# Gated cross-attention and expert feed-forward: a reordered prelude, and the row maxima's transposes one unit later

## The chip, the cores and the metric

The kernel runs on one core of a Trainium2 chip. The core has a matrix engine (TensorE, PE in the rows; PEld is its loading of weights), a vector engine (VectorE, DVE), an activation engine (ScalarE, ACT), a general engine (GpSimd, POOL), and SyncE (SP), which here only issues transfers. The transfers run on the core's 16 DMA engines. The metric is the device time of one execution in microseconds; lower is better.

## The reference

For each of 32 samples, x is 128 by 128 and the memory ctx is 128 by 256, its left half the keys K, its right half the values V. There are 16 heads of width 8.

```python
x = x + tanh(g_xattn) * attention(ctx, layernorm(x), b, seq_len)
x = x + tanh(g_ffn)   * ffn(layernorm(x), wi, bi, wo, bo, lora_A, lora_B, gate_w, gate_b)
# attention: logits = (Q * 8**-0.5) @ K.T + b + MASK * (key >= seq_len); softmax over keys; @ V
# ffn: scores = softmax(x @ gate_w.T + gate_b); the two highest experts per token
#      out = sum_e gate_e * (relu(x @ wi.T + bi + x @ A_e.T @ B_e.T) @ wo.T + bo)
```

## The kernel before

**Precision by parts.** Q and K are split into three bf16 parts each, and a logit is the sum of six part products, laid out as rows of one contraction. This contraction lives in the tile `stack`: a row group of 8 partitions per head and half, six of them part products, row 6 the bias of the keys (left side ones), row 7 the row maximum of each query (other side ones). `stack` has four slots; a slot takes two pairs, a pair being two samples. The parts are made in `part` with the head index on the partitions' wrong side, so each pair is copied into its slot by six transfers of 128 KB (`pair_to_stack`, L362), split by which part they need: one after the first part is there (s_t1), three after the second (s_t2), two after the third (s_t3). Besides these a slot gets two transfers of ones (`fixed_rows`, L335 and L336), one of zeros where the maxima will stand (`clear_max`, L341), and one with the bias (`bias_to_stack`, L350).

**Bias.** GpSimd adds mask and b for all 32 samples and splits the sum into three bf16 parts (`bias_sum`, `bias_split`). The line for slot 0 is laid out by 12 small matmuls (`place_bias`) and copied by ScalarE (`copy_line`, L645); the lines of all later slots come by six small transfers that ScalarE issues (`later_lines`, L653). SyncE waits for these six in `bias_to_stack(1)`.

**Prelude.** Pairs 0 to 2 (LEAD = 3) are prepared by ScalarE and VectorE before the loop: K's permutation (`permute_k`, L661), x normalised (L1130), transposes (L860, L868), parts (L678, L1140, L686, L1145).

**Main loop.** Rounds q = 0 to 18. A round has two samples i and four units c each. In unit (i, c) TensorE makes 512 raw scores per query row for sample 2q+i (`sc1`, L903), VectorE takes their row maxima (`row_max`, L1177), and TensorE makes the scores again, transposed and with the maximum subtracted, for sample 2(q-2)+i (`sc2`, L909); ScalarE takes exp of those (L693) and TensorE multiplies by V, two units behind (L935). The maxima of round q-1 are split on GpSimd at the start of round q (`split_max`, L543 to L549), transposed by TensorE after unit (0, 1) (`transpose_max`, L921), copied by ScalarE (`copy_max`, L705), and sent to the stack by ScalarE's queue (`max_to_stack`, L710, 64 KB). `sc2` of round q+1 waits for that landing. Each round also prepares pair q+3: GpSimd permutes K and normalises x, TensorE transposes into `qk_t`, ScalarE makes the first part (L678), a float copy (L682) and the second part (L686), GpSimd the rests (L525, L530); SyncE copies to the stack, and in even rounds loads the next four samples of ctx (512 KB) and x (256 KB). In rounds 0 and 2 SyncE also writes the ones of slots 2 and 3, in round 9 it loads the weights. VectorE takes the statistics of samples 12 and up inside the loop (`stats_of`, L1090).

**Feed-forward.** After round 15 the loop drains, and eight groups of four samples pass through the experts.

Each engine executes its own instructions in the order of the program and waits on semaphores. SyncE issues its transfers in order too: one that waits holds back all behind it.

## Time and profile before

| | us |
|---|---|
| median of 2 runs | 308.85 (307.7 to 310.0) |
| the profiled execution | 308.43 |
| its span | 306.7 |
| TensorE busy, share of the span | 253.7, 83% |
| VectorE busy | 228.3, 74% |
| ScalarE busy | 166.9, 54% |
| GpSimd busy | 135.7, 44% |
| prelude and rounds 0 and 1 | 0 to 45.55 |
| rounds 2 to 14 | 45.55 to 154.09 |
| rest of the loop | 154.09 to about 177 |
| feed-forward | about 177 to 306.7 |

The span is the time from the first to the last instruction of the program; about 1.7 us of the profiled execution's time lie outside it. The boundaries of the rounds are the starts of the first `sc1` matmul of each. An engine's busy share is a mean over stages with different limits, so the stages are read one by one, and in each the waits of the engine that ends it.

### The profile page before, as it was taken

How to read it: one execution, taken by the hardware profiler on the slowest of the kernel's cores; microseconds unless marked ns; L12 is line 12 of the kernel's file. 1: busy time of each engine (PE TensorE's matmuls, PEld its weight loads, DVE VectorE, ACT ScalarE, POOL GpSimd, SP SyncE). 2: the span in 40 equal slices, each digit the busy share in tenths (PEclk: the TensorE clock that was granted, in tenths of full speed). 3: DMA queues.
4: the chain of work that ended last, by engine and by line, in shares of the span. 5: the costliest groups of instructions: out<-in, count | busy, mean ns of one | idle time of the engine just before them, and what ended most of it. 6: DMA issues, size and time to landing. Idle time of an engine off the chain costs nothing.

```text
span 306.7 us, 8176 instructions
## 1 busy us (share of the span) xinstructions
PE 253.7 (83%) x2946; PEld 176.1 (57%) x2946; DVE 228.3 (74%) x755; ACT 166.9 (54%) x340; POOL 135.7 (44%) x305
## 2 busy tenths in 40 slices
PE   0433739989877988999998859999999999999884
PEld 0221414545444544455554538788888889898764
DVE  4743847989878898888886786888888797877431
ACT  2422018878767887887878774445354444424220
POOL 4485373787776777742334120505050505304020
PEclk9999999999999999999999998999999999999999
DMA  4999996689865667594000000010101010101011
GB/s 127 226 200 178 228 190 165 125 160 218 188 173 110 158 132 170 100 195 114 11 11 11 4 0 2 0 34 2 35 2 34 0 37 0 35 2 34 0 36 34
DMA packets 51203, 26.70 MB, mean 87 GB/s; under 512 B 8244, under 2 KB 51036, under 8 KB 51164
## 3 DMA queue, kind: packets, MB, share of 16 engines
q1 hardware_dynamic: 48080, 25.06, 39.3%
q10 hardware_dynamic: 3084, 1.13, 1.7%
q8 instruction: 24, 0.39, 0.5%
q14 instruction: 15, 0.12, 0.1%
HBM read 7.25 MB, written 2.10 MB: 30 GB/s over the span
## 4 chain that ended last, share of the span: by engine, by line
PE 31%; issue 24%; POOL 16%; DVE 10%; DMA 10%; ACT 6%; ACTq 2%; SPq 0%; POOLq 0%; DVEq 0%
PE bank L989 8%; PE bank L903 6%; PE bank_max L1020 5%; PE bank L935 4%; DMA stack<-max_rows 4%; DVE negmax L1177 3%; DMA X<-in_x_dram 3%; POOL part L530 3%; DMA bias_line<-bias_part 3%; POOL x_part L562 2%; POOL rstd L558 2%; POOL base L574 2%; POOL rest L525 2%; POOL rstd L488 2%; ACT probs L693 1%
## 5 line engine op out<-in xcount | busy, mean ns | idle before, releaser
L1177 DVE TENSOR_REDUCE negmax<-bank 128x4 f32<-128x512 f32 x128 | 86.3, 681 | 19.5 <-PE bank L903 18.6
L693 ACT ACTIVATE probs<-bank 128x512 f32<-128x512 f32 x128 | 76.6, 605 | 31.9 <-PE bank L909 31.0
L903 PE MATMUL bank<-stack 64*128 64x128 bf16 x512 | 53.7, 232 | 15.4 <-DVE negmax L1177 8.7
L935 PE MATMUL bank<-probs,vpad 128*32 128x128 f32 x1024 | 54.8, 286 | 5.4 <-issue 3.1
L903 PEld LDWEIGHTS bank<-stack 64*128 64x128 bf16 x512 | 30.7, 99 | 41.5 <-issue 23.7
L989 PE MATMUL bank<-u_part,b_part 128*128 128x512 f32 x192 | 52.0, 399 | 0.1
L909 PE MATMUL bank<-stack 64*128 64x128 bf16 x512 | 51.3, 221 | 0.5 <-ACT probs L693 0.5
L751 ACT ACTIVATE h<-bank,bi_col 128x512 f32<-128x512 f32 x32 | 22.0, 688 | 45.5 <-PE bank L989 45.5
L989 PEld LDWEIGHTS bank<-u_part,b_part 128*128 128x128 f32 x192 | 35.4, 188 | 8.5 <-ACT h L751 0.5
L558 POOL TENSOR_TENSOR rstd<-veps,half_neg 128x4 f32<-128x4 f32 x8 | 8.1, 1016 | 60.8 <-DVE veps L1217 60.8
L935 PEld LDWEIGHTS bank<-probs,vpad 128*32 128x32 f32 x1024 | 20.7, 108 | 23.1 <-issue 12.4
L1020 PE MATMUL bank_max<-woT,hsum 128*128 128x128 f32 x256 | 30.7, 278 | 2.1 <-DVE hsum L1310 1.7
L1020 PEld LDWEIGHTS bank_max<-woT,hsum 128*128 128x128 f32 x256 | 29.2, 192 | 4.1 <-DVE hsum L1310 4.0
L1310 DVE SCALAR_TENSOR_TENSOR hsum<-bank,nbi_col,h 128x512 f32<-128x512 f32 x32 | 23.4, 744 | 10.6 <-PE bank L989 10.6
L909 PEld LDWEIGHTS bank<-stack 64*128 64x128 bf16 x512 | 28.9, 95 | 3.5 <-issue 2.2
L989 PE MATMUL bank<-x_part,wi_part 128*128 128x512 f32 x96 | 29.0, 410 | 0.7 <-DVE hsum L1310 0.7
L525 POOL TENSOR_TENSOR rest<-full,part 128x512 f32<-128x512 f32 x13 | 15.0, 1157 | 17.5 <-ACT full L682 17.5
L860 PE MATMUL bank<-ident,kperm 128*128 128x128 f32 x32 | 8.5, 354 | 15.6 <-ACT kperm L661 14.6
L530 POOL TENSOR_TENSOR part<-rest,part 128x512 bf16<-128x512 f32 x13 | 15.0, 1155 | 10.7 <-ACT part L686 10.7
L989 PEld LDWEIGHTS bank<-x_part,wi_part 128*128 128x128 f32 x96 | 16.7, 191 | 4.7 <-DVE hsum L1310 2.1
L562 POOL TENSOR_TENSOR x_part<-xT,x_part 128x512 fp32r<-128x512 f32 x8 | 10.3, 1282 | 17.7 <-ACT x_part L733 17.7
L719 ACT ACTIVATE xhat<-X,nmean,rstd 128x128 f32<-128x128 f32 x32 | 13.2, 483 | 7.1 <-DVE nmean L1221 6.9
(126 smaller groups left out, 409.6 us busy)
## 6 DMA issues: line engine op xcount, KB each, us to landing
stack<-part SPq DMA_DIRECT2D x96, 128.0 KB, 3.6
KV<-in_ctx_dram SPq DMA_DIRECT2D x7, 512.0 KB, 5.5
out_dram<-res SPq DMA_DIRECT2D x8, 256.0 KB, 2.3
X<-in_x_dram SPq DMA_DIRECT2D x7, 256.0 KB, 6.0
stack<-onesb SPq DMA_DIRECT2D x8, 128.0 KB, 6.3
stack<-zerosb SPq DMA_DIRECT2D x8, 128.0 KB, 4.7
stack<-bias_line SPq DMA_DIRECT2D x8, 128.0 KB, 4.3
stack<-max_rows ACTq DMA_DIRECT2D x16, 64.0 KB, 3.3
```

Source lines behind the costliest of these rows:

```text
L525: pool.tensor_tensor(halves(rest[:, p % 2, :]), halves(full[:, :]), pair_part(0, p), ALU.subtract).then_inc(s_rest, 1)
L530: pool.tensor_tensor(pair_part(2, p), halves(rest[:, p % 2, :]), pair_part(1, p), ALU.subtract).then_inc(s_t3, 1)
L562: pool.tensor_tensor(x_part[:, g % 2, 1, :], xT[:, g % 2, :], x_part[:, g % 2, 0, :], ALU.subtract).then_inc(s_x_lo, 1)
L693: act.activation(probs[:, i % 4, :], sc2[i % 2][:, :], ACT.Exp).then_inc(s_exp, 1)
L751: act.activation(h1[:, c, :], chunk_bank(i)[:, :], ACT.Relu, bias=bi_col[:, c:c + 1]).then_inc(s_h1, 1)
L903: mm = pe.matmul(sc1[i % 2][:, j * 128:(j + 1) * 128], stack[at, s, h0 + j, q0:q0 + 128], stack[at, s, h0 + j, 512 + q0:640 + q0], start=T ...
L909: mm = pe.matmul(sc2[k % 2][:, j * 128:(j + 1) * 128], stack[at, t, h0 + j, 512 + q0:640 + q0], stack[at, t, h0 + j, q0:q0 + 128], start=T ...
L935: mm = pe.matmul(o_acc[32 * j:32 * j + 32, c0:c0 + 128], v_window(n, UNITS2[c], j), probs[:, i % 4, j * 128:(j + 1) * 128], start=(c in (0 ...
L989: mm = pe.matmul(dst, w[a], v[b], start=(start and k == 0), stop=(closed or (stop and k == 2)), skip_group_check=closed)
L1020: mm = pe.matmul(bank_out[:, t * 128:(t + 1) * 128], hsum[:, c, t * 128:(t + 1) * 128], woT[:, c, :], start=(c == 0), stop=(c == FC - 1))
L1177: dve.tensor_reduce(negmax[:, p % 2, n % 2, u * G:(u + 1) * G], bank_cols(sc1[i % 2]), AX.X, ALU.max, negate=True).then_inc(s_max, 1)
L1310: dve.scalar_tensor_tensor(out=hsum[:, c, :], in0=chunk_bank(i)[:, :], scalar=nbi_col[:, c:c + 1], in1=h1[:, c, :], op0=ALU.max, op1=ALU.a ...
```

## The change

- The ctx of the first 12 samples is loaded as K alone (512 B per row), and V of these samples in two transfers behind the copies of pair 2.
- The ones of slot 0 are no longer transferred: VectorE and GpSimd each fill half of slot 0 with ones before the zeros are written to it. x and K of batch 2 and x of batch 3 are issued behind these zeros.
- Two slots' bias lines (LINES = 2) are made by matmuls and ScalarE copies. The six small transfers are for slots 2 to 7, are issued at the end of round 0, and SyncE waits for them in `bias_to_stack(2)`; the VectorE memset of the lines stands at the end of its prelude.
- For pairs 0 to 2 ScalarE issues two of the three s_t2 copies.
- The gates' loads stand later on ScalarE, the loads of `seq_col` and `b` first. On GpSimd `bias_sum` stands ahead of `power(0)`.
- VectorE takes no statistics in round 0, and those of samples 12 to 15 in round 1.
- In the loop the maxima are transposed after unit (0, 2) instead of (0, 1), and ScalarE copies them in unit (0, 3), between exp and the float copy, with the issue behind.
- In round 0 GpSimd makes pair 3's parts before it permutes K of pair 4.

```diff
+    LINES = 2
...
-        ZEROS = 5
+        ZEROS = 3
+        ONES_LINE = 5
...
+        def slot_words(s):
+
+            return stack[:, s, :, :].rearrange("p h c -> p (h c)").bitcast(F32)
+
+        def residues(i):
+
+            return [r for r in range(len(QPART)) if max(QPART[r], KPART[r]) == i]
+
+        def products(p, r):
+
+            s, t, c0 = (p // 2) % SLOTS, (p // 2) % 2, 256 * (p % 2)
+            dst = stack[r:r + STEP * (ROWS - 1) + 1:STEP, s, :, :].rearrange("p h (s c) -> p h s c", s=2)
+            first, step = QPART[r], PARTS + KPART[r] - QPART[r]
+            return dst[:, :, :, c0:c0 + 256], part[:, t, first:first + step + 1:step, c0:c0 + 256]
...
+            def load_k(k):
+                lo, hi = BATCHES[k]
+                sp.dma_start(KV[:, lo:hi, 0:D], ctx_t[:, lo:hi, 0:D]).then_inc(s_kv[k], 16)
+
+            def load_v(lo, hi):
+                sp.dma_start(KV[:, lo:hi, D:2 * D], ctx_t[:, lo:hi, D:2 * D]).then_inc(s_v[0 if lo == 0 else 1], 16)
...
-                if Q == 0:
-                    sp.wait_ge(s_line, 1)
-                if Q == 1:
+                if Q < LINES:
+                    sp.wait_ge(s_line, Q + 1)
+                if Q == LINES:
                     sp.wait_ge(s_lines, 16 * 2 * PARTS)
...
-                s, t, c0 = (p // 2) % SLOTS, (p // 2) % 2, 256 * (p % 2)
                 sp.wait_ge((s_t1, s_t2, s_t3)[i], p + 1)
-                for r in range(len(QPART)):
-                    if max(QPART[r], KPART[r]) == i:
-                        dst = stack[r:r + STEP * (ROWS - 1) + 1:STEP, s, :, :].rearrange("p h (s c) -> p h s c", s=2)
-                        first, step = QPART[r], PARTS + KPART[r] - QPART[r]
-                        sp.dma_start(dst[:, :, :, c0:c0 + 256], part[:, t, first:first + step + 1:step, c0:c0 + 256]
-                                     ).then_inc(s_stack[p % len(s_stack)], 16)
+                for r in residues(i)[0:1 if i == 1 and p < LEAD else None]:
+                    sp.dma_start(*products(p, r)).then_inc(s_stack[p % len(s_stack)], 16)
...
-            for k in range(3):
-                load_x(k)
-                load_kv(k)
+            load_x(0)
+            load_k(0)
+            load_x(1)
+            load_k(1)
+            sp.wait_ge(s_pool_const, ZEROS)
+            sp.wait_ge(s_ones, 2)
+            clear_max(0)
+            load_x(2)
+            load_k(2)
             load_x(3)
-            sp.wait_ge(s_pool_const, ZEROS)
-            fixed_rows(0)
-            clear_max(0)
             for i in range(PARTS):
                 pair_to_stack(0, i)
             bias_to_stack(0)
-            load_kv(3)
+            sp.wait_ge(s_pool_const, ONES_LINE)
+            fixed_rows(1)
+            load_k(3)
             for i in range(PARTS):
                 pair_to_stack(1, i)
-            fixed_rows(1)
             clear_max(1)
             bias_to_stack(1)
-            load_x(4)
             for i in range(PARTS):
                 pair_to_stack(2, i)
+            load_v(0, 4)
+            load_x(4)
+            load_v(4, 12)
...
+            pool.memset(zerosb[:, :].bitcast(F32), 0.0).then_inc(s_pool_const, 1)
+            pool.memset(slot_words(0)[:, 2048:4096], ONES).then_inc(s_ones, 1)
             pool.iota(key_id[:, :], pattern=[[1, S]], base=0, channel_multiplier=0,
                       allow_small_or_imprecise_dtypes=True).then_inc(s_pool_const, 1)
-            pool.memset(zerosb[:, :].bitcast(F32), 0.0).then_inc(s_pool_const, 1)
...
+                if n < 12:
+                    pool.wait_ge(s_v[0 if n < 4 else 1], 16)
+                else:
+                    pool.wait_ge(s_kv[batch_of(n)], 16)
...
             bias_places()
+            bias_sum()
             pool.wait_ge(s_pow, 1)
             power(0)
-            bias_sum()
+            bias_split()
             power(1)
-            bias_split()
             power(2)
...
+                if q == 0:
+                    first_rest(q + 3)
+                    third_part(q + 3)
...
-            act.dma_start(seq_row[:, :], seq_len.rearrange("b o -> o b").to_broadcast([128, B])).then_inc(s_seq, 16)
             act.dma_start(seq_col[:, :], seq_len).then_inc(s_col, 16)
             act.dma_start(b_rows[:, :], b.rearrange("(o k) -> o k", o=1).to_broadcast([B, S])).then_inc(s_b, 16)
-            act.dma_start(gates[:, 0:1], g_xattn.rearrange("(o k) -> o k", o=1).to_broadcast([128, 1])).then_inc(s_gates, 16)
-            act.dma_start(gates[:, 1:2], g_ffn.rearrange("(o k) -> o k", o=1).to_broadcast([128, 1])).then_inc(s_gates, 16)
-
-            def copy_line():
-
-                act.wait_ge(s_lineT, 1)
-                act.activation(bias_line[:, 0:512], bank[4][0:ROWS, :], ACT.Copy).then_inc(s_line, 1)
+            act.dma_start(seq_row[:, :], seq_len.rearrange("b o -> o b").to_broadcast([128, B])).then_inc(s_seq, 16)
+
+            def load_gates():
+                act.dma_start(gates[:, 0:1], g_xattn.rearrange("(o k) -> o k", o=1).to_broadcast([128, 1])).then_inc(s_gates, 16)
+                act.dma_start(gates[:, 1:2], g_ffn.rearrange("(o k) -> o k", o=1).to_broadcast([128, 1])).then_inc(s_gates, 16)
+
+            def share_of_copies(p):
+                act.wait_ge(s_t2, p + 1)
+                for r in residues(1)[1:]:
+                    act.dma_start(*products(p, r)).then_inc(s_stack[p % len(s_stack)], 16)
+
+            def copy_line(Q):
+
+                act.wait_ge(s_lineT, Q + 1)
+                act.activation(bias_line[:, 512 * Q:512 * Q + 512], bank[4 + 2 * Q][0:ROWS, :], ACT.Copy).then_inc(s_line, 1)
...
             second_part(0)
+            share_of_copies(0)
+            copy_line(0)
             first_part(1)
+            permute_k(2)
             second_part(1)
-            copy_line()
-            later_lines()
-            permute_k(2)
+            share_of_copies(1)
+            copy_line(1)
             first_part(2)
+            load_gates()
             second_part(2)
-            act.wait_ge(s_gates, 32)
-            act.activation(tanh_g[:, :], gates[:, :], ACT.Tanh).then_inc(s_tanh, 1)
+            share_of_copies(2)
...
-                            if c == 2 and 0 <= q - 1 < PAIRS:
-                                copy_max(q - 1)
                             if c == 2 and LEAD <= q + 3 < PAIRS:
                                 first_part(q + 3)
                             if c == 3 and 0 <= q - 1 < PAIRS:
-                                max_to_stack(q - 1)
+                                copy_max(q - 1)
                             if c == 3 and LEAD <= q + 3 < PAIRS:
                                 float_copy(q + 3)
+                            if c == 3 and 0 <= q - 1 < PAIRS:
+                                max_to_stack(q - 1)
                         else:
                             if c == 2 and LEAD <= q + 3 < PAIRS:
                                 second_part(q + 3)
+                        if (q, i, c) == (0, 1, 3):
+                            later_lines()
+                            act.wait_ge(s_gates, 32)
+                            act.activation(tanh_g[:, :], gates[:, :], ACT.Tanh).then_inc(s_tanh, 1)
...
+            def place_bias(Q):
+
+                if Q == 0:
+                    pe.wait_ge(s_bias, 7)
+                    pe.wait_ge(s_place, 3)
...
-                        if i == 0 and c == 1 and 0 <= q - 1 < PAIRS:
+                        if i == 0 and c == 2 and 0 <= q - 1 < PAIRS:
...
-            dve.memset(bias_line[:, 512:].bitcast(F32), 0.0).then_inc(s_blank, 1)
+            dve.memset(slot_words(0)[:, 0:2048], ONES).then_inc(s_ones, 1)
+            moments_of(0)
             dve.memset(max_part[:, :, :, :], 0.0).then_inc(s_dve_const, 1)
...
+            dve.memset(bias_line[:, 512 * LINES:].bitcast(F32), 0.0).then_inc(s_blank, 1)
...
+                        if q == 1:
+                            later = 12 + c
+                        if q >= 1 and later < B and (c == 2 if q % 2 == 0 else i == 0 and (q == 1 or c in (1, 2))):
```

SyncE's queue at the start of the program, before and after. These are its transfers in order; `part` are copies of pairs, `onesb` and `zerosb` the ones and zeros.

```order
L328 DMA X<-in_x_dram 128x4x128
L335 DMA stack<-onesb 16x8x512
L336 DMA stack<-onesb 16x8x512
L341 DMA stack<-zerosb 16x8x512
L362 DMA stack<-part 16x16x256 x6
L350 DMA stack<-bias_line 16x8x512
L324 DMA KV<-in_ctx_dram 128x4x256
L362 DMA stack<-part 16x16x256 x6
L335 DMA stack<-onesb 16x8x512
L336 DMA stack<-onesb 16x8x512
L341 DMA stack<-zerosb 16x8x512
L350 DMA stack<-bias_line 16x8x512
```

```order
L367 DMA stack<-zerosb 16x8x512
L354 DMA X<-in_x_dram 128x4x128
L343 DMA KV<-in_ctx_dram 128x4x128
L354 DMA X<-in_x_dram 128x4x128
L384 DMA stack<-part 16x16x256 x4
L376 DMA stack<-bias_line 16x8x512
L361 DMA stack<-onesb 16x8x512
L362 DMA stack<-onesb 16x8x512
L343 DMA KV<-in_ctx_dram 128x4x128
L384 DMA stack<-part 16x16x256 x4
L367 DMA stack<-zerosb 16x8x512
L376 DMA stack<-bias_line 16x8x512
```

Slot 0's ones are gone from the queue, the copies of a pair are four instead of six, and the line of slot 1 follows pair 1 at once.

ScalarE from the second part of pair 1 on, up to the first maxima, before and after.

```order
L686 ACTIVATE part<-rest 128x2x256
L645 ACTIVATE bias_line<-bank 16x512
L653 DMA bias_line<-bias_part 1x28x128 x6
L661 ACTIVATE kperm<-KV 128x128 x2
L678 ACTIVATE part<-bank 128x2x256
L686 ACTIVATE part<-rest 128x2x256
L766 ACTIVATE tanh_g<-gates 128x2
L678 ACTIVATE part<-bank 128x2x256
L682 ACTIVATE full<-bank 128x512
L686 ACTIVATE part<-rest 128x2x256
L705 ACTIVATE max_rows<-bank_max 128x256
```

```order
L727 ACTIVATE part<-rest 128x2x256
L681 DMA stack<-part 16x16x256 x2
L686 ACTIVATE bias_line<-bank 16x512
L719 ACTIVATE part<-bank 128x2x256
L675 DMA gates<-in_g_xattn_dram 128x1
L676 DMA gates<-in_g_ffn_dram 128x1
L727 ACTIVATE part<-rest 128x2x256
L681 DMA stack<-part 16x16x256 x2
L719 ACTIVATE part<-bank 128x2x256
L723 ACTIVATE full<-bank 128x512
L727 ACTIVATE part<-rest 128x2x256
L694 DMA bias_line<-bias_part 1x24x128 x6
```

The six small transfers moved from ahead of pair 2 to behind pair 3, where round 1's copies stand behind them.

ScalarE in a round of the loop, from the third exp on, before and after.

```order
L705 ACTIVATE max_rows<-bank_max 128x256
L678 ACTIVATE part<-bank 128x2x256
L693 ACTIVATE probs<-bank 128x512
L710 DMA stack<-max_rows 16x8x256
L682 ACTIVATE full<-bank 128x512
```

```order
L719 ACTIVATE part<-bank 128x2x256
L734 ACTIVATE probs<-bank 128x512
L746 ACTIVATE max_rows<-bank_max 128x256
L723 ACTIVATE full<-bank 128x512
L751 DMA stack<-max_rows 16x8x256
```

The copy of the maxima moved behind one exp and one first part, and their transfer behind the float copy.

## Rows read from the trace of the kernel before

**Rows 1.** Stretches of the loop: us, busy per engine, clock, DMA share, GB/s.
```profile
20.66:34.29 13.63, 5.61 (x37) 3.22 (x37) 7.04 (x14) 3.04 (x6) 5.80 (x39) 1.00 1.14 186
34.29:45.55 11.26, 5.87 (x38) 3.34 (x39) 6.90 (x16) 2.21 (x4) 8.26 (x21) 1.00 1.14 215
45.55:54.01 8.46, 8.14 (x120) 4.28 (x120) 6.43 (x14) 6.51 (x13) 3.06 (x6) 1.00 0.64 159
...
78.40:88.74 10.34, 7.38 (x143) 4.03 (x139) 7.75 (x25) 6.66 (x15) 8.12 (x20) 1.00 0.74 193
88.74:96.55 7.81, 7.31 (x138) 4.01 (x139) 7.09 (x23) 6.68 (x14) 4.35 (x11) 1.00 0.63 127
...
105.44:113.81 8.37, 7.38 (x138) 4.03 (x139) 7.79 (x24) 6.69 (x14) 5.88 (x15) 1.00 0.67 135
```

**Rows 2.** The chain that ended last, in time: start us, us, what.
```profile
17.93 7.75 DMA bias_line<-bias_part
25.69 0.56 SPq L350
...
26.30 4.75 DMA X<-in_x_dram
...
37.98 7.32 DMA stack<-max_rows
```

**Rows 3.** Timeline, VectorE in prelude and round 0: start us, us, instruction, idle before.
```profile
1.22 1.55 DVE L1148 MEMSET bias_line<- 16x1792 f32 x1 [1.22 <-PEq L1441]
...
24.09 2.08 DVE L1177 TENSOR_REDUCE negmax<-bank 128x4 f32<-128x512 f32 x3
31.07 0.29 DVE L1090 BATCH_NORM_STATS2 stats<-X 128x6 f32<-128x128 f32 x1 [4.90 <-DMA X<-in_x_dram]
```

**Rows 4.** Timeline, ScalarE's queue in the prelude.
```profile
14.76 3.94 ACTq L653 DMA_DIRECT2D bias_line<-bias_part  x5
```

**Rows 5.** Timeline, GpSimd in the prelude.
```profile
6.98 0.71 POOL L455 TENSOR_SCALAR mask_rows<-key_id,seq_colf 32x128 f32<-32x128 f32 x1
```

**Rows 6.** Timeline, SyncE's queue around the starts of rounds 2 and 6.
```profile
45.80 0.62 SPq L324 DMA_DIRECT2D KV<-in_ctx_dram  x1
46.47 0.55 SPq L328 DMA_DIRECT2D X<-in_x_dram  x1
...
81.35 0.63 SPq L324 DMA_DIRECT2D KV<-in_ctx_dram  x1
82.02 0.54 SPq L328 DMA_DIRECT2D X<-in_x_dram  x1
```

**Rows 7.** Transfers: KB each, us to landing; issues at 46.5, 82.0 and 108.9.
```profile
X<-in_x_dram SPq DMA_DIRECT2D x1, 256.0 KB, 5.4
...
X<-in_x_dram SPq DMA_DIRECT2D x1, 256.0 KB, 6.2
...
stack<-max_rows ACTq DMA_DIRECT2D x1, 64.0 KB, 4.6
```

**Rows 8.** The tile of the maxima's rows: all its transfers to landing.
```profile
DMA to landing us min/median/max: 2.0/3.3/7.3
```

**Rows 9.** Timeline, TensorE: waits in rounds 4, 6, 7, 10 and 13.
```profile
64.73 0.28 PE L921 MATMUL bank_max<-identb,max_part 128*128 128x128 bf16 x2 [1.05 <-POOL max_part L549]
...
88.74 0.21 PE L903 MATMUL bank<-stack 64*128 64x128 bf16 x1 [1.56 <-DMA stack<-max_rows]
...
116.36 0.28 PE L921 MATMUL bank_max<-identb,max_part 128*128 128x128 bf16 x2 [0.74 <-POOL max_part L549]
...
139.71 0.28 PE L921 MATMUL bank_max<-identb,max_part 128*128 128x128 bf16 x2 [0.38 <-POOL max_part L549]
```

**Rows 10.** Timeline, ScalarE and its queue in rounds 7 and 9.
```profile
92.22 0.54 ACTq L710 DMA_DIRECT2D stack<-max_rows  x1
92.39 0.62 ACT L693 ACTIVATE probs<-bank 128x512 f32<-128x512 f32 x1
...
108.92 0.55 ACTq L710 DMA_DIRECT2D stack<-max_rows  x1
```

37 lines of the change are left out of this document (17 added, 20 removed).

## The prediction

> **What bounds the kernel now.** I read the stretches by round first, then the chain that ended last, then the timelines at the chain's long pieces, then the transfers' times to landing. The last 130 us (feed-forward) contain nothing that is edited, so everything is decided ahead of 154 us. There, rounds 0 and 1 take 13.63 and 11.26 us for work that takes 7.81 us in a good round such as 7, although they hold less of it; the DMA share in them is 1.14 at 186 and 215 GB/s [rows 1]. So up to 45.55 us the transfers are full. The chain names three pieces [rows 2]: the six small bias transfers (the last issued at 17.93, landed 7.75 later), the load of x for samples 12 to 15, which SyncE could issue only at 26.30, behind the bias of slot 1, and the first maxima's rows (issued 37.98, landed 7.32 later). Round 2 starts 0.25 us after that landing. The late x hits VectorE, which has the statistics of sample 12 in the middle of round 0: idle 4.90 us [rows 3].
>
> From round 2 on two things lengthen rounds. In rounds 4, 6 and 8 TensorE waits 1.05 us each for GpSimd's split of the maxima, in 10 and 13 0.74 and 0.38: five waits, 4.27 us [rows 9]. And round 6 ends 1.56 us late because the maxima's rows land late [rows 9]: its 10.34 us [rows 1] are the longest of all.
>
> One fact about the transfers carries most of what follows. The maxima's rows are on ScalarE's queue and yet take 2.0 to 7.3 us [rows 8]: 7.32 while SyncE's queue is full, and in round 9, behind a transfer of zeros, 4.6 [rows 7]. In round 6 they land at 88.5, just behind x (82.02 + 6.2 = 88.2) [rows 6, 7, 9]. I read this as first come, first served over both queues.
>
> **A rule against that reading.** The Trainium skill's page "DMA: Bandwidth & Descriptors", section "Queues, rings and completion order", says that each DMA engine goes round-robin between the queues packet by packet. By it a 64 KB transfer on the otherwise empty ScalarE queue would never wait for a backlog of SyncE's. The trace does not agree (7.32 us). What it would mean is rival 1.
>
> **Term 1: start of round 2.** *VectorE.* The statistics leave round 0, so the 4.90 us go. But its first maximum hardly comes earlier than 24.09 [rows 3]: `bias_sum` now stands before `power(0)` on GpSimd (0.71 for its largest piece [rows 5], some 0.8 in all on the path to the first x hat), place_bias and the line's copy stand in front of pair 1's first part, and the memset that took 1.55 for 1792 columns [rows 3] takes about 1.3 for 1536 at the end of the prelude. Against it ScalarE no longer issues 3.94 us of small transfers [rows 4] ahead of pair 2. I take the first maximum at 23.9, eight of about 0.69 (2.08 for three [rows 3]) to 29.6, round 1 with four statistics to 38. *Issue of the first maxima's rows.* In round 0 ScalarE ends pair 3's second part at about 28.7; the six small transfers (3.94/5 = 0.79 each [rows 4]) hold it until 33.5; first part, copy and issue follow: 35.2 against 37.98. *Landing.* It waits for the queue. Two transfers of ones are gone and two copies of each pair are issued beside SyncE, so the first bias line lands at about 16.5 and not just before 20.66. From there, before, 13.63 x 186 + 11.26 x 215 = 4.96 MB landed by 45.55 [rows 1]. Now K of samples 8 to 11 needs 0.26 MB less, slot 2's bias 0.13 less, V of samples 0 to 11 0.79 more: 5.36 MB, which is 24.9 us at 215 GB/s and 26.8 at 200. So 41.4 to 43.3; I take 42.3 for the start of round 2: **-3.2 us**. Bounds: 38.3, when VectorE ends round 1 (-7.2), and 44 (-1.5). So of 4.90 us of stall removed, some is left in the full queue, and VectorE waits for the maxima's rows.
>
> The slot 0 memsets on VectorE and GpSimd I cost at nothing: the memset of 1.55 us that they replace on VectorE lies beside the first x load, and 2048 columns at that rate are 1.8. The gates' loads and the second `place_bias` lie in ScalarE's and TensorE's idle time there.
>
> **Term 2: what moves to round 2.** The small transfers, issued from 28.8 to 33.5 behind SyncE's backlog, land at about 41. SyncE waits for them before slot 2's bias, and behind that stand the six copies of pair 4 and the loads of ctx and x for samples 16 on. Eight issues at 0.62 to 0.65 [rows 6] put the latter at 45.7 and 46.3, 4 us into round 2 instead of 0.25 and 0.9. The second maxima's rows, issued about 5.6 us into round 2, are then behind x, which lands 5.4 after its issue [rows 7]: 51.7, and round 2 takes 10 us instead of 8.46 [rows 1]. If SyncE is released 2 us earlier, nothing happens. Bounds 0 and +1.8, and some for rounds 3 and 4, where ones and zeros queue ahead: **+1.2**.
>
> **Term 3: GpSimd's waits.** One unit later (a little over 1 us) the split is done in every round, so all 4.27 us of waiting go. But a round also ends with a landing. Rounds 6 and 8 end by it already, their transfers behind ctx loads, so their 2.10 buy nothing. Of round 4's 1.05 I count half, of round 10's nothing (the weights' loads stand ahead of the later issue), of round 13's all 0.38: **-0.9**. Bounds 0 and -4.3.
>
> **Term 4: the later issue.** In round 7, without a GpSimd wait, the maxima's rows are issued at 92.22, 3.48 after the start at 88.74 [rows 9, 10]. Now exp of unit 3 (92.39, 0.62 [rows 10]) runs ahead of the copy (0.38): issue at about 93.5, 4.75 after the start. That is 1.27 later, behind one more copy of 128 KB. Where there is slack it is free: round 7 has about 1.0, rounds 3, 5 and 14 1 to 2. Round 9 has none: 108.92 + 4.6 = 113.5 and the next round starts at 113.81 [rows 1, 7, 10]. Rounds 11 and 12 are like it. If the landing is set by what is ahead in the queue, a later issue costs only the 128 KB (0.6); if by its issue, all 1.27. I take 0.8, 0.8 and 0.6 for these three, and 1.2 together for 3, 5, 7, 8 and 10: **+3.4**. Bounds 0 and +6.
>
> **Sum.** -3.2 + 1.2 - 0.9 + 3.4 = +0.5 us on the profiled execution's 308.43: 308.9, and as the median before stands 0.4 above that execution, I say **309.0**. Feed-forward adds nothing.
>
> **Rivals.**
>
> 1. *The maxima's rows don't wait for SyncE's backlog.* Then round 2 starts at 38.3 (-7.2), every round issues at 4.75 and lands within 3 us, all 4.27 of GpSimd's waits come back and round 6's 1.56 too: 308.4 - 13 = 295.4. Against it: 7.32, and 88.5 behind 88.2. Chance 0.04. This is what the Trainium skill's page named above would lead to.
>
> 2. *The queue matters, but less than I count*: term 1 -5.2, term 2 0, term 3 -2, term 4 +1, together -6.2 and more, since a fuller prelude leaves less backlog: 301 to 302.5. For it: round 14 and rounds 3 and 5 have slack. Chance 0.13.
>
> 3. *The later issue drags a round of loads with it (slower).* Once the issue falls behind the loads of ctx and x also in rounds 2 and 4, each becomes like round 6 (10.34), +1.8 and +1.6; with term 4 at 1.27 for rounds 9, 11 and 12 and 0.6 for five others (+6.8), term 1 at -2.5, term 3 at -0.9: -2.5 + 3.4 + 6.8 - 0.9 = +6.8, 315.2. It decides as soon as rounds 2 to 14 take over 9.4 us more against a gain of 3.2. Chance 0.12.
>
> 4. *The prelude gives nothing* because the same bytes must pass (start of round 2 at 45), and the rest as I have it: 311.5. Chance 0.11.
>
> My own forecast, 304 to 313, has 0.60. The chances by 2% (about what a measurement of this kernel can tell from no change; 302.7 and 315.0): faster 0.17, same 0.71, slower 0.12. The range that leaves out rival 1 and the ends of 2 and 3 is 302 to 315.
>
> **What would show it.** Start of round 2 (its first scores on TensorE): 42.3; VectorE with no wait for x in round 0 over 1 us; the first maxima's rows issued at 35 and landing 6 to 7 us later; the small bias transfers landing near 41 with SyncE waiting for them. In the loop: no wait of TensorE for the split; issues of the maxima's rows 4.7 to 4.8 after a round's start; waits of TensorE for their landing in rounds 2, 6, 8, 9, 11 and 12. Wrong would be: landings within 3 us under a full queue, or rounds 9, 11 and 12 no longer than before.

## The result, and the profile after

| | before | after |
|---|---|---|
| median of the runs on one chip, us | 307.61 (10 runs, 304.82 to 310.84) | 318.56 (11 runs, 312.20 to 328.18) |
| ratio, with its 95% interval | | 1.0228 [1.0161, 1.0294] |
| profiled execution / span, us | 308.43 / 306.7 | 323.59 / 321.9 |
| mean granted clock of the profiled execution | 0.994 | 0.939 |

The change makes the kernel slower: the interval lies above 1, though not all of it above 1.02. The ratio leaves disturbed runs out and rests on four of the twelve executions of after, so it lies below the quotient of the medians (1.036); on 307.61 it is 314.6 us, 5.6 above my 309.0 and inside the range of 302 to 315 by 0.4. The runs of after reach a mean clock of 0.926 to 0.977 and spread over 16 us; that spread is itself part of what has to be explained. The execution that is taken apart here is one of the long ones, 323.59 us, 9 us above those 314.6: its shares are those of this execution.

Stretches of after, first round 1, then rounds 2 to 4, 7, 9, 11, 12 and 14, then the rest of the loop and the feed-forward (columns as in [rows 1]: us, busy of PE, PEld, DVE, ACT, POOL, clock, DMA share, GB/s):

```profile
29.27:43.13 13.86, 5.85 (x38) 3.10 (x39) 7.36 (x18) 2.08 (x5) 10.88 (x26) 1.00 1.17 231
43.13:53.10 9.97, 7.70 (x121) 4.50 (x121) 6.40 (x14) 6.45 (x13) 4.23 (x9) 1.00 0.85 198
53.10:63.40 10.30, 7.29 (x138) 4.11 (x139) 7.26 (x23) 6.71 (x14) 6.89 (x16) 1.00 0.75 128
63.40:72.94 9.54, 8.64 (x139) 4.70 (x140) 7.93 (x24) 7.00 (x14) 4.80 (x11) 0.82 0.66 171
...
91.37:100.50 9.13, 8.61 (x139) 4.62 (x140) 7.46 (x23) 6.89 (x14) 3.84 (x10) 0.81 0.49 97
...
109.55:118.06 8.51, 7.30 (x138) 4.11 (x139) 7.25 (x23) 6.71 (x14) 5.71 (x15) 1.00 0.68 133
...
126.54:137.30 10.76, 7.28 (x138) 4.11 (x139) 6.69 (x18) 6.69 (x14) 6.81 (x19) 0.93 0.72 123
137.30:147.22 9.92, 9.34 (x140) 4.99 (x140) 6.72 (x18) 6.99 (x14) 2.36 (x6) 0.73 0.52 105
...
156.09:164.63 8.54, 7.36 (x144) 4.25 (x140) 6.59 (x19) 6.71 (x16) 2.96 (x9) 1.00 0.04 10
164.63:190.00 25.37, 23.19 (x313) 13.48 (x310) 16.14 (x79) 16.93 (x39) 7.21 (x21) 0.81 0.03 8
190.00:321.90 131.90, 124.73 (x760) 104.32 (x757) 92.76 (x332) 52.06 (x100) 34.45 (x30) 0.94 0.06 17
```

The last two stretches and rounds 2 to 14 as a whole, before:

```profile
45.55:154.09 108.54, 96.90 (x1782) 53.21 (x1783) 92.59 (x272) 86.37 (x181) 68.07 (x163) 1.00 0.66 143
154.09:176.80 22.71, 20.45 (x327) 12.12 (x323) 16.14 (x79) 17.51 (x40) 7.10 (x21) 1.00 0.04 9
176.80:306.70 129.90, 119.67 (x745) 101.15 (x744) 93.67 (x332) 51.37 (x99) 34.47 (x30) 0.99 0.06 17
```

The span grew by 15.2 us: round 2 starts 2.4 us earlier (43.13 against 45.55), rounds 2 to 14 take 121.50 instead of 108.54 (+13.0), and what follows 157.3 instead of 152.6 (+4.7), with the same work at a lower clock. Before, the longest of the rounds 2 to 14 was 10.34 and the good ones 7.8; after, none is under 8.4. In rounds 4, 7 and 12 the clock is well below full, and there TensorE is busy for 8.64, 8.61 and 9.34 us with 139 or 140 matmuls that take 7.28 at full clock: 4.7 us of the 13.0. (The 0.93 of round 11 comes from the wait at its end, in which the clock fell; its matmuls take 7.28.)

The clock column can't be read for the rounds 0 to 2, here and in [rows 1]: the trace has its first clock record at 50.43 us before and at 47.02 after, and the 1.00 ahead of them only means that none is there. The matmuls by V tell more. In round 2 of the kernel before:

```profile
49.86 0.65 PE L935 MATMUL bank<-probs,vpad 128*32 128x128 f32 x8
...
51.46 0.43 PE L935 MATMUL bank<-probs,vpad 128*32 128x128 f32 x8
```

So round 2 began at the lower of the clock's two levels, in the kernel before until about 50 us and in the changed one until about 47 (0.66 us at 46.09, 0.43 at 47.15).

Round by round, before and after: length, issue of the maxima's rows after the round's start, and from there to their landing, in us.

| round | length | issue | landing |
|---|---|---|---|
| 3 | 7.9, 10.3 | 3.6, 4.3 | 2.4, 5.8 |
| 4 | 8.7, 9.5 | 4.6, 5.6 | 3.4, 3.7 |
| 5 | 7.8, 8.5 | 3.6, 4.3 | 3.2, 4.0 |
| 6 | 10.3, 9.9 | 4.6, 4.3 | 5.5, 5.4 |
| 7 | 7.8, 9.1 | 3.5, 5.6 | 3.3, 2.1 |
| 8 | 8.9, 9.1 | 4.6, 4.8 | 3.9, 4.0 |
| 9 | 8.4, 8.5 | 3.5, 4.3 | 4.6, 4.0 |
| 10 | 8.4, 8.5 | 4.3, 4.3 | 3.1, 4.0 |
| 11 | 8.0, 10.8 | 3.6, 4.3 | 4.2, 6.2 |
| 12 | 7.6, 9.9 | 3.5, 6.4 | 3.9, 2.8 |
| 13 | 8.4, 8.9 | 3.8, 4.2 | 3.4, 2.0 |
| 14 | 7.8, 8.5 | 3.3, 4.1 | 2.4, 2.0 |

After, eight of these rounds (3 to 6 and 8 to 11) end 0.25 us after their landing; before, four did (6, 9, 11 and 12). But 8.8 of the 11.4 us that the rounds 3 to 14 grew lie in four of them: 3 and 11, where the landing took 3.4 and 2.1 us longer, and 7 and 12, which ran in part at the lower clock.

TensorE's waits in rounds 2 to 14, after (us in total, times, longest):

```profile
PE bank L952 <- DMA stack<-max_rows: 15.8, 9, 4.6
PE bank L952 <- ACT probs L734: 4.8, 10, 1.2
...
PE bank_max L970 <- POOL max_part L580: 0.4, 1, 0.4
```

and before:

```profile
PE bank L903 <- DMA stack<-max_rows: 5.8, 2, 4.2
PE bank_max L921 <- POOL max_part L549: 4.3, 5, 1.1
...
PE bank L903 <- ACT probs L693: 0.6, 2, 0.3
```

So the waits for GpSimd's split are gone but for 0.4 us, and 10 us more of waiting for the landing and 4.2 us of waiting for exp have come. (The longest wait for the landing in each list, 4.6 and 4.2 us, is the one that ends at round 2's start.)

The prelude and round 2 of after, in the chain that ended last:

```profile
34.57 8.31 DMA stack<-max_rows
...
48.20 4.50 DMA stack<-max_rows
```

VectorE there (first maximum; the wait for x):

```profile
23.97 2.00 DVE L1227 TENSOR_REDUCE negmax<-bank 128x4 f32<-128x512 f32 x3
...
32.90 0.30 DVE L1139 BATCH_NORM_STATS2 stats<-X 128x6 f32<-128x128 f32 x1 [2.32 <-DMA X<-in_x_dram]
```

SyncE's queue, from the zeros of slot 2 to the loads for samples 16 on:

```profile
38.71 0.60 SPq L367 DMA_DIRECT2D stack<-zerosb  x1
40.26 0.56 SPq L376 DMA_DIRECT2D stack<-bias_line  x1
...
46.20 0.62 SPq L350 DMA_DIRECT2D KV<-in_ctx_dram  x1
46.86 0.55 SPq L354 DMA_DIRECT2D X<-in_x_dram  x1
```

SyncE waits under 1 us for the small bias transfers (39.31 to 40.26). The loads go out at 46.20 and 46.86, at nearly the same time as before [rows 6] although the round began 2.4 us earlier, and the second maxima's rows (issued 48.20, landed 52.70) come down behind x (46.86 + 5.1).

### The profile page after: what moved, and what is told of

Same layout as the page of the kernel before. It is cut to its first block, busy times and chain, and to the rows that moved or that the text cites. A ratio compares the mean times of both kernels' runs of the same rounds, so it can differ in the third digit from the quotient of the medians.

```text
span 321.9 us, 8203 instructions
## 1 busy us (share of the span) xinstructions
PE 266.5 (83%) x2958; PEld 184.4 (57%) x2958; DVE 228.2 (71%) x756; ACT 168.1 (52%) x341; POOL 137.2 (43%) x306
## 4 chain that ended last, share of the span: by engine, by line
PE 36%; issue 24%; DMA 14%; POOL 10%; ACT 7%; DVE 5%; ACTq 2%; DVEq 0%; POOLq 0%
DMA stack<-max_rows 14%; PE bank L1038 8%; PE bank L984 7%; PE bank L952 6%; PE bank_max L1069 5%; PE bank L958 2%; POOL x_part L593 2%; ACT max_rows L746 2%; ACT part L719 2%; ACT probs L734 2%; POOL rstd L589 2%; POOL base L605 2%; ACTq L694 2%; PE bank L907 1%; POOL base L602 1%
## 5 line engine op out<-in xcount | busy, mean ns | idle before, releaser
L734 ACT ACTIVATE probs<-bank 128x512 f32<-128x512 f32 x128 | 75.1, 600 | 48.9 <-PE bank L958 46.0
L952 PE MATMUL bank<-stack 64*128 64x128 bf16 x512 | 55.0, 237 | 27.3 <-DMA stack<-max_rows 15.8
L952 PEld LDWEIGHTS bank<-stack 64*128 64x128 bf16 x512 | 31.8, 101 | 56.1 <-issue 35.5
L984 PE MATMUL bank<-probs,vpad 128*32 128x128 f32 x1024 | 58.8, 306 | 4.3 <-POOL vpad L550 3.6
L958 PE MATMUL bank<-stack 64*128 64x128 bf16 x512 | 54.8, 233 | 0.0
L984 PEld LDWEIGHTS bank<-probs,vpad 128*32 128x32 f32 x1024 | 21.9, 113 | 22.9 <-issue 11.3
L958 PEld LDWEIGHTS bank<-stack 64*128 64x128 bf16 x512 | 31.1, 100 | 4.6 <-issue 3.5
L547 POOL COPY vpad<-KV 128x96 f32<-128x96 f32 x32 | 8.7, 272 | 28.9 <-PE bank L984 28.7
```

Source lines behind the costliest of these rows:

```text
L734: act.activation(probs[:, i % 4, :], sc2[i % 2][:, :], ACT.Exp).then_inc(s_exp, 1)
L952: mm = pe.matmul(sc1[i % 2][:, j * 128:(j + 1) * 128], stack[at, s, h0 + j, q0:q0 + 128], stack[at, s, h0 + j, 512 + q0:640 + q0], start=T ...
L958: mm = pe.matmul(sc2[k % 2][:, j * 128:(j + 1) * 128], stack[at, t, h0 + j, 512 + q0:640 + q0], stack[at, t, h0 + j, q0:q0 + 128], start=T ...
L984: mm = pe.matmul(o_acc[32 * j:32 * j + 32, c0:c0 + 128], v_window(n, UNITS2[c], j), probs[:, i % 4, j * 128:(j + 1) * 128], start=(c in (0 ...
```

## The experiments

**The two halves of the change.** `prelude_only` is the changed kernel with the loop's part of the diff undone; `loop_only` is the kernel before with that part alone:

```diff
-                            if c == 2 and 0 <= q - 1 < PAIRS:
-                                copy_max(q - 1)
                             if c == 2 and LEAD <= q + 3 < PAIRS:
                                 first_part(q + 3)
                             if c == 3 and 0 <= q - 1 < PAIRS:
-                                max_to_stack(q - 1)
+                                copy_max(q - 1)
                             if c == 3 and LEAD <= q + 3 < PAIRS:
                                 float_copy(q + 3)
+                            if c == 3 and 0 <= q - 1 < PAIRS:
+                                max_to_stack(q - 1)
...
-                        if i == 0 and c == 1 and 0 <= q - 1 < PAIRS:
+                        if i == 0 and c == 2 and 0 <= q - 1 < PAIRS:
                             transpose_max(q - 1)
```

> The changed kernel with the loop part taken back: maxima transposed after unit (0, 1), copied in unit (0, 2), issued ahead of the float copy. My theory (the later issue costs what the prelude gives and more): round 2 starts at 43 as in the changed kernel, rounds 3 to 14 are again 7.6 to 8.9 us each apart from the one or two behind loads of ctx and x, TensorE waits 1.05 us for the split in rounds 4, 6 and 8 again, and the kernel is 1 to 4 us faster than before (304 to 307). Rival (the prelude itself is the cause, through loads and copies that now come in round 2 to 4): no faster than before, 308 to 313, rounds 2 to 4 above 9 us.

> The kernel before with the loop part alone: maxima transposed after unit (0, 2), copied in unit (0, 3), issued behind the float copy. My theory: TensorE never waits for the split, but waits for the landing of the maxima's rows in most rounds; rounds 3 to 12 are 8.4 us or longer, and the kernel is 5 to 12 us slower than before (313 to 320), with granted clock below 0.98. Rival (the prelude is the cause): within 2 us of before.

Measured: prelude_only 306.74 (11 runs), ratio 0.9989 [0.9934, 1.0043]; loop_only 320.31 (5 runs), ratio 1.0348 [1.0252, 1.0444]. The loop's edit is the whole loss, and the new prelude alone gives nothing that can be told from noise. Where its gain goes is seen in rounds 2 to 4 of prelude_only's profiled execution (309.66 us):

```profile
42.23:52.92 10.69, 8.50 (x121) 4.45 (x122) 6.52 (x14) 6.63 (x13) 4.74 (x11) 1.00 1.02 201
52.92:62.05 9.13, 8.68 (x139) 4.54 (x140) 7.46 (x23) 7.01 (x14) 4.29 (x10) 0.81 0.81 131
62.05:71.89 9.84, 7.38 (x139) 4.05 (x140) 7.59 (x24) 6.66 (x14) 7.69 (x19) 1.00 0.72 187
```

Round 2 starts at 42.23, 3.3 earlier, and rounds 2 to 4 take 29.66 instead of 25.04 (45.55 to 70.59 before, [rows 1] for the first): 4.6 given back, 1.3 of it in round 3, at a clock of 0.81 (8.68 busy against 7.38 in round 4). Round 5 has such a stretch as well, so the clock has a part in what this execution gives back.

**Is it the copy of 128 KB ahead in the queue?** `first_copy_behind`: the changed kernel, with the first copy of each pair of the loop issued together with those that need the second part.

```diff
+                if p >= LEAD and i == 0:
+                    return
...
-                for r in residues(i)[0:1 if i == 1 and p < LEAD else None]:
+                for r in (residues(0) + residues(1) if i == 1 and p >= LEAD else
+                          residues(i)[0:1 if i == 1 and p < LEAD else None]):
```

> The changed kernel, but in the loop a pair's first product copy (128 KB) is issued by SyncE only behind the second part, so that it no longer stands ahead of the maxima's rows. If the landing is set by the place in the queue, the maxima's rows land some 0.5 us sooner in rounds where that copy stood ahead of them (5, 8, 9, 10), which become 8.0 instead of 8.5: 3 to 5 us less than the changed kernel, 310 to 312. If the landing follows the issue by a fixed time, nothing changes (314 to 315).

315.47 (5 runs), ratio 1.0269 [1.0186, 1.0352]: not told from the changed kernel's. That copy isn't what costs the time.

**Does the clock fall because TensorE waits?** `busy_pe`: the changed kernel with 8 matmuls more at each round's start, ahead of the wait for the landing; nothing reads their results.

```diff
+                        pe.wait_ge(s_mTc, p + 1)
+                        for _ in range(8):
+                            pe.matmul(bank_max[:, :].bitcast(F32)[:, 256:384], ident[:, :], ident[:, :],
+                                      start=True, stop=True)
```

> The changed kernel with eight matmuls of 128 columns more on TensorE at the start of every round from 2 on, ahead of the wait for the maxima's rows; nothing reads what they write. They take about 1.8 us, where TensorE waited for the landing anyway by 0.7 to 3 us. If the granted clock of 0.93 to 0.97 comes from TensorE's waits at the rounds' starts, it rises to 0.99 in nearly all runs, and the time is no longer spread from 312 to 328 but within some 3 us; the mean comes down to 312 to 316. If the clock has another cause, the clock stays at 0.93 to 0.97 and the time is 2 to 8 us longer than the changed kernel's.

333.87 (5 runs), ratio 1.0864 [1.0796, 1.0931], so no gain: the matmuls cost more than the clock. But rounds 2 on to the drained loop run at full clock throughout:

```profile
46.00:189.60 143.60, 132.50 (x2206) 85.60 (x2201) 100.37 (x307) 95.89 (x202) 73.70 (x181) 1.00 0.51 110
```

against 0.94 for rounds 2 to 14 of after. With TensorE's idle time at the rounds' starts filled, the clock doesn't fall in them. So it is their idle time that it falls by.

**Which part of the loop's edit?** Three kernels, each the kernel before with one piece of the edit: `transposes_later` (transposes after unit (0, 2), and so the copy in (0, 3), issue ahead of the float copy), `issue_later` (only the issue behind the float copy), and then `copy_later` (only the copy moved).

The move on TensorE, in transposes_later alone:

```diff
-                        if i == 0 and c == 1 and 0 <= q - 1 < PAIRS:
+                        if i == 0 and c == 2 and 0 <= q - 1 < PAIRS:
                             transpose_max(q - 1)
```

The copy on ScalarE, in transposes_later and copy_later:

```diff
-                            if c == 2 and 0 <= q - 1 < PAIRS:
-                                copy_max(q - 1)
                             if c == 2 and LEAD <= q + 3 < PAIRS:
                                 first_part(q + 3)
                             if c == 3 and 0 <= q - 1 < PAIRS:
+                                copy_max(q - 1)
                                 max_to_stack(q - 1)
```

The issue on ScalarE, in issue_later:

```diff
-                            if c == 3 and 0 <= q - 1 < PAIRS:
-                                max_to_stack(q - 1)
                             if c == 3 and LEAD <= q + 3 < PAIRS:
                                 float_copy(q + 3)
+                            if c == 3 and 0 <= q - 1 < PAIRS:
+                                max_to_stack(q - 1)
```

> The kernel before; only the maxima's transposes stand after unit (0, 2) instead of (0, 1), and ScalarE's copy with its transfer's issue behind it stands in unit (0, 3), still ahead of the float copy. Both parts of the loop's edit (TensorE one unit later; issue behind the float copy) lengthened the time together to 1.035. Theory A (the later issue by itself costs: a round that ends with the landing is the issue's delay plus the latency): the issue comes about 0.8 us later than 3.48 after a round's start, less the 0.4 to 0.6 of a float copy that still stands behind, so +0.4 to +0.6 in about 9 rounds, less the split waits of 4.27 that go: 308 to 311. Theory B (what costs is the transpose in a unit later, which the float copy's place does not touch): nearly all of loop_only's +10 remains, 316 to 320. Theory C (the clock): as A, plus 1.5 to 3 us for each drop of the granted clock in the loop.

> The kernel before; only the issue of the maxima's rows stands behind the float copy (0.4 to 0.6 us later), with transposes and copy where they were. Theory A (later issue costs what it is later by): 0.5 us in rounds 6, 8, 9, 11 and 12, a part of it in the others: +2 to +4, 309.5 to 311.5. Theory B (the transposes' place costs): no change, 307 to 308. The split waits on TensorE stay at 4 us in all either way.

> The kernel before with the transposes where they were (after unit (0, 1)) and only ScalarE's copy of the maxima moved behind the exp of unit (0, 3), directly ahead of the issue. transposes_later, which moved both, issued at 4.27 us after a round's start and took 310.7 to 326.9. Theory A (a round lasts from the issue to the landing, and the issue is set by where the copy stands): issues at 3.9 to 4.3 in most rounds and 4.4 in rounds 4, 6 and 8, the split's waits of 4.27 us stay besides, landing waits rise to 6 to 10 us, time 311 to 320. Theory B (what costs is the transposes' later place on TensorE): 306 to 309.

Measured: transposes_later 318.15 (5 runs, from 310.65 at a mean clock of 0.994 to 326.87 at 0.927; no ratio, since the runs are too far apart); issue_later 306.03, ratio 0.9939 [0.9884, 0.9993]; copy_later 324.22 (5 runs, 316.15 at 0.980 to 354.20 at 0.761; nothing here explains that last one), ratio 1.0328 [1.0189, 1.0467], from two of its five runs. The copy's place alone does it; the transposes need not move at all. So of the two theories the one about the later issue holds where the copy makes it late, and not where the issue alone is moved in the program.

How much the place costs without the clock is seen in transposes_later's profiled execution (315.32 us), whose rounds 2 to 14 ran at full clock, against 108.54 us before:

```profile
44.15:157.76 113.61, 96.19 (x1783) 54.34 (x1784) 92.64 (x272) 86.33 (x181) 69.67 (x169) 1.00 0.65 140
```

That is 5.1 us, the split's waits that went already taken off. TensorE's waits for exp there are 8.3 us, in 12 rounds, up to 1.2 each.

Why the issue moved free of charge, ScalarE's timeline in round 12 of issue_later shows:

```profile
135.37 0.38 ACT L705 ACTIVATE max_rows<-bank_max 128x256 bf16<-128x256 bf16 x1
135.63 0.61 ACT L678 ACTIVATE part<-bank 128x512 bf16<-128x512 f32 x1
135.94 0.56 ACTq L710 DMA_DIRECT2D stack<-max_rows  x1
136.11 0.62 ACT L693 ACTIVATE probs<-bank 128x512 f32<-128x512 f32 x1
136.59 0.63 ACT L682 ACTIVATE full<-bank 128x512 f32<-128x512 f32 x1
```

In the program the issue stands behind the exp (L693) and the float copy (L682), yet it starts ahead of both and lies beside the first part, 3.6 us after the round's start (3.5 before). So it did not wait for those two to run; I read this as ScalarE's issuing side having handed them over before they began. It does cost when it stands right behind the copy that it waits for. copy_later's round 12:

```profile
143.02 0.60 ACT L693 ACTIVATE probs<-bank 128x512 f32<-128x512 f32 x1
143.51 0.38 ACT L705 ACTIVATE max_rows<-bank_max 128x256 bf16<-128x256 bf16 x1
143.92 0.54 ACTq L710 DMA_DIRECT2D stack<-max_rows  x1
144.50 0.60 ACT L682 ACTIVATE full<-bank 128x512 f32<-128x512 f32 x1 [0.62 <-ACT max_rows L705]
```

The issue comes 4.5 us after the round's start (139.42) instead of 3.5, and ScalarE stands for 0.62 us in each of 12 rounds, after which exp is late for TensorE. Which share of the 3.3% is the later landing, which the idle ScalarE and which the clock, no run separates. Waits in copy_later, whole span:

```profile
PE bank L903 <- ACT probs L693: 7.8, 12, 1.2
ACT full L682 <- ACT max_rows L705: 7.6, 12, 0.7
```

**Transposes later without the late copy.** `copy_ahead`: the kernel before, transposes after unit (0, 2) as in the change, but the copy ahead of the exp of unit (0, 3).

```diff
-                            if c == 2 and 0 <= q - 1 < PAIRS:
-                                copy_max(q - 1)
                             if c == 2 and LEAD <= q + 3 < PAIRS:
                                 first_part(q + 3)
+                            if c == 2 and 0 <= q - 1 < PAIRS:
+                                copy_max(q - 1)
```

> The kernel before with the transposes after unit (0, 2), as in the changed kernel, but ScalarE's copy between the first part and the exp of unit (0, 3), so that it needn't wait for that exp. Theory A (the issue's time decides): the copy starts at about 3.1 instead of 3.87 after a round's start, issue at 3.5 to 3.7 as before, the split's waits of 4.27 us go (0.3 us in rounds 4 and 8 stay): 305 to 308. Theory B (TensorE's later transposes cost): over 311, with landing waits as in the changed kernel.

305.48 (11 runs), ratio 0.9939 [0.9885, 0.9993]. In round 5 of its profiled execution (310.77 us), which starts at 68.57, the issue comes at 3.68:

```profile
71.80 0.41 ACT L705 ACTIVATE max_rows<-bank_max 128x256 bf16<-128x256 bf16 x1
72.07 0.64 ACT L693 ACTIVATE probs<-bank 128x512 f32<-128x512 f32 x1
72.25 0.54 ACTq L710 DMA_DIRECT2D stack<-max_rows  x1
```

With loop_only at 1.0348 and this at 0.9939, one ScalarE instruction on the wrong side of one exp is worth 4% (the two also differ in the issue's place, which by issue_later costs nothing). Whether the split's 4.3 us of waits bring anything can't be told: the ratio would give back 1.9 us, its interval 0.2 to 3.5, and issue_later, which keeps 4.1 us of these waits, has the same ratio.

**What ate the prelude's gain, and the best version.** `loads_behind` (on the kernel before) and `prelude_loads_behind` (on prelude_only) let SyncE issue the zeros, the bias and the first copy of the new pair ahead of the loop's loads (`load_kv`, `load_x`), which stand between the two pieces of this diff:

```diff
+                if LEAD <= q + 3 < PAIRS:
+                    if (q + 3) % 2 == 0:
+                        clear_max((q + 3) // 2)
+                        bias_to_stack((q + 3) // 2)
+                    pair_to_stack(q + 3, 0)
...
-                    if (q + 3) % 2 == 0:
-                        clear_max((q + 3) // 2)
-                        bias_to_stack((q + 3) // 2)
-                    for i in range(PARTS):
+                    for i in range(1, PARTS):
```

> The kernel before; in the loop SyncE issues the zeros, the bias and the first copy of the new pair, and only then the loads of ctx and x for an even round, so that the maxima's rows no longer fall behind these loads in time. Theory A (first come, first served on the transfers: round 6's 10.34 us is the maxima's rows behind x): round 6 falls to 8.5 to 9, round 8 by 0.5, so 305 to 306. Theory B (the loads' place doesn't matter, since the bytes of the round must pass anyway): 307 to 308, and the wait of 1.56 us at the start of round 7 stays.

> The changed prelude with the loop part of before (prelude_only, 306.7), and the loop's loads behind the first copy as in loads_behind. In prelude_only rounds 2 and 4 took 10.7 and 9.8 us, both with their maxima's rows behind a load of x. Theory A (first come, first served): rounds 2, 4 and 6 come down to 8.5 to 9 us, in sum -3 to -4: 303 to 304. Theory B (the same bytes pass anyway): 306 to 307, with the waits for the landing at 8 to 9 us in all.

loads_behind 305.71, ratio 0.9920 [0.9877, 0.9962]; prelude_loads_behind 304.57, ratio 0.9883 [0.9844, 0.9921]. Rounds 2 to 4 of the latter, to be held against those of prelude_only:

```profile
43.87:52.37 8.50, 8.03 (x120) 4.27 (x122) 6.45 (x14) 6.53 (x13) 3.06 (x6) 1.00 0.92 200
52.37:60.18 7.81, 7.38 (x142) 4.01 (x139) 7.16 (x24) 6.70 (x15) 5.85 (x15) 1.00 0.73 152
60.18:68.90 8.72, 7.31 (x142) 4.00 (x139) 7.30 (x25) 6.66 (x15) 6.71 (x16) 1.00 0.91 180
```

Round 2 starts 1.6 us later, and rounds 2 to 4 take 25.03 instead of 29.66. `split_first` adds that GpSimd computes `power` behind the split instead of ahead of it, and `prelude_loads_copy_ahead` is prelude_loads_behind with the edit of copy_ahead. GpSimd's part of split_first (VectorE's use of the result moves from unit (0, 0) to (0, 2)):

```diff
+                if q % 2 == 0 and q >= 2 and q // 2 + 3 < len(BATCHES):
+                    power(q // 2 + 3)
...
-                if q % 2 == 1 and q // 2 + 4 < len(BATCHES):
-                    power(q // 2 + 4)
```

> prelude_loads_behind (304.6) with GpSimd's power of an even round moved from ahead of the split of the maxima to behind it, so that the split is done 1 us earlier in rounds 4, 6 and 8. Theory A (TensorE's 1.05 us waits for the split lie on the path where the landing does not end the round): issues in rounds 4, 6 and 8 at 3.6 instead of 4.6, 1.5 to 3 us less: 301.5 to 303. Rival (the landing is set by the queue, so an earlier issue in those three rounds buys nothing): 304 to 305.

> The changed kernel with two moves: ScalarE's copy of the maxima stands ahead of the exp of unit (0, 3) instead of behind it, its transfer's issue where it was before, and the loop's loads of ctx and x stand behind the first copy of the new pair. Changed prelude and transposes after unit (0, 2) stay. Theory A (of the change only the copy's place cost): the gains of prelude_loads_behind (304.6) and of copy_ahead's missing split waits (4.27 us, of which a part pays) add up: 301.5 to 303.5. Rival (with the transposes later, the queue's backlog ends each round, whatever the copy): 305 or more, with landing waits over 8 us.

split_first 303.38 (5 runs), ratio 0.9863 [0.9775, 0.9950], the lowest of all, though its interval holds that of prelude_loads_behind; its round 4 takes 7.82 instead of 8.72, but round 5 ends with a late landing in both and takes 9.32 instead of 9.25.

prelude_loads_copy_ahead 305.63 (6 runs), ratio 0.9891 [0.9827, 0.9955]: the rival's time. Its waits for the landing are 8.4 us, for the split 0.3. The transposes' later place adds nothing to the better queue. So of the change at most the prelude is worth keeping, and only with the loads moved; since loads_behind on the kernel before reaches 0.9920, even that prelude's own share (0.9883 against 0.9920) can't be told from noise.

## Why the prediction was right or wrong

- **What bounds the kernel.** Right for rounds 0 and 1, and right in that a round ends with the landing of its maxima's rows. What I did not draw from it: with the issue at 3.6, a landing of about 4 (3.9 to 4.6 in rounds 8, 9, 11 and 12 before) and 0.25 to start, a round is 7.85 us, hardly more than the 7.8 of its work. So in these rounds the circle and the work were about equal, and I read the slack of the others as room for the later issue.
- **First come, first served.** That the maxima's rows suffer from SyncE's backlog is borne out: 8.31 us for 64 KB at 34.57 under a full queue, and the loads' place on SyncE worth about 1% with a prelude that fills it. Before, no packet of the first maxima's rows, issued at 37.98, moved until 41.4, while SyncE's queue moved 0.66 MB. But the order is looser than I said, and the landing at 88.5 behind x at 88.2 proves less than I took it to. ScalarE's queue is q10 in the trace; of the 144 packets of that transfer it had moved 130 between 83.0 and 86.6 us, while x was still coming, and only the last 14 came later:

```profile
q10 hardware_dynamic: 130, 0.06, 6.3%
```

  So once the transfer moves, the packets of the two queues run mixed, and the round-robin rule that I set against my reading is not refuted by the 7.32 us. What falls is that such a transfer lands as if the other queue were empty. That the copy of 128 KB ahead matters (a part of term 4) fell with first_copy_behind.
- **Term 1** (-3.2): -2.4 in the changed kernel, -3.3 in prelude_only. First maximum 23.97 (23.9 forecast), issue 34.57 (35.2), start 43.13 (42.3). The landing took 8.3 and not 6 to 7. VectorE had no wait for x in round 0, as forecast, but one of 2.32 us in round 1. Right within its bounds.
- **Term 2** (+1.2): round 2 took 9.97 (10 forecast, +1.5). The cause is only partly mine: SyncE waited 0.95 us for the small transfers; the rest is that it issues nearly without a pause, so the loads stand at 46.20 (45.34 in prelude_only), hardly moved by what the prelude saves. I put most of the cost in round 2; in prelude_only rounds 3 to 5 pay too, two of them by the clock, and the prelude's net is nothing: near rival 4's result, by another way than its late start of round 2.
- **Term 3** (-0.9): the waits went, 4.3 to 0.4, and bought nothing that a run can tell, here or in copy_ahead and prelude_loads_copy_ahead. It was right to count only a part.
- **Term 4** (+3.4, bounds 0 to +6) **is the step that failed**, in size and in one half of its mechanism. Rounds 3 to 14 take 111.5 instead of 100.1: +11.4, where terms 3 and 4 together were +2.5. The issue was less late than I said. In most rounds at full clock it comes at 4.28 and not at 4.75: exp of unit 3 starts 0.28 earlier, since the copy no longer stands ahead of it, and the copy starts 0.1 before that exp ends. That is 0.7 to 0.8 later in rounds 3, 5, 9 and 11, and no later in rounds 6 and 10, where GpSimd's split had made it 4.60 and 4.30. What I had wrong is the landing. I counted 2.2 us for three rounds and 1.2 for five others, with landings that take what they took before and at most one copy of 128 KB more. They took 4.0 us in the median instead of 3.3 [rows 8]. In round 3, 0.7 of issue and 3.4 of landing, less 1.65 of slack, are its +2.4, so "where there is slack it is free" was wrong; in round 11, without slack, 0.7 and 2.1 are its +2.7. Why just these two landings were so late is not shown. In round 9, for which I had 0.8, the landing took 0.6 less, and the round grew by 0.14. Rounds 4, 7 and 12 issued at 5.6, 5.6 and 6.4, by the lower clock. The tile of the maxima's rows in after:

```profile
DMA to landing us min/median/max: 2.0/4.0/8.3
```

- **Left out of term 4: ScalarE held by the issue.** In rounds 13 and 14 of after the landings have about 2.5 us of slack, and the rounds are still 0.45 and 0.75 longer. ScalarE in round 14, and TensorE behind it:

```profile
159.77 0.38 ACT L746 ACTIVATE max_rows<-bank_max 128x256 bf16<-128x256 bf16 x1
160.18 0.54 ACTq L751 DMA_DIRECT2D stack<-max_rows  x1
160.76 0.60 ACT L710 ACTIVATE bT<-bank 128x512 f32<-128x512 f32 x1 [0.62 <-ACT max_rows L746]
```

```profile
162.48 0.21 PE L952 MATMUL bank<-stack 64*128 64x128 bf16 x1 [1.18 <-ACT probs L734]
```

- **Left out altogether: the clock.** I wrote that feed-forward adds nothing. TensorE's waits of 2.42, 2.05 and 2.90 us ahead of rounds 4, 7 and 12 were followed by stretches at half clock (4.7 us of busy time). Round 7's start:

```profile
91.40:94.81 3.41, 3.41 (x43) 1.73 (x43) 1.92 (x7) 1.57 (x3) 0.68 (x3) 0.50 0.78 159
94.81:98.22 3.41, 3.35 (x64) 1.84 (x62) 3.31 (x12) 3.04 (x7) 1.87 (x4) 1.00 0.45 78
```

  The 1.25 us ahead of round 3 were followed by none. The stretches behind round 14, which nothing edited, took 4.7 us more at 0.81 and 0.94. Together 9.4 of the profiled execution's 15.2; in shorter executions it is less. That of first_copy_behind, at 315.38 us, starts round 2 at 41.22, takes 117.14 us for rounds 2 to 14 at 0.96 (+8.6) and 155.3 for the rest at 0.95 (+2.7). In transposes_later the run at 0.994 is 2.4 us above the median before of its chip, the one at 0.927 18.6. Why the clock stays low at the loop's end is open: TensorE's waits in the 40 us behind round 14 are no longer than before (1.2 us at most, before 2.0).
- **The rivals.** Rival 3 had the direction and, partly by luck, the number: 314.6 by the ratio stands beside its 315.2. Rounds 2 to 14 took 13.0 more against its threshold of 9.4, but 4.7 of that is the clock, which it did not have, and the rounds that it made long, 2 and 4, grew by 1.5 and 0.8; what grew was 3, 7, 11 and 12. It had 0.12. Rival 1 is out: the landing of 8.31 us under a full queue is against it. Rival 2 is out by the time, and rival 4's start of round 2 at 45 by 43.13. That 314.6 lies inside the range, and on the side of no change, is luck too: it does so by 0.4 us, while my own forecast of 304 to 313 is missed and term 4 is beyond its bound.

## What to carry to other kernels

When a value goes round a loop through several engines and a transfer, add up the whole circle (issue after the start, landing, restart) and hold it against the round's own work: where they are equal, there is no room for a later issue, and the landing must be taken with its spread and not as a fixed time. Then ask what a wait does to TensorE's clock. Ask of a moved instruction which one it now stands behind on its own engine, and what is handed over behind it when it blocks; here the transposes and the issue were free to move and the copy was not. A gain ahead of a loop stays only if the transfers that follow it are ordered so that the loop's critical one goes first.
